# Inverse norms by logarithm, exponential and a Newton step in a fused two-layer attention block, with a new order of the stages

## The diff under test

- The inverse norms, so far one power on GpSimd for each tile, become a logarithm and an exponential of minus half of it on ACT, and one Newton step of three operations on DVE. ACT's exponential now comes from a table that also has the logarithm; this table is loaded once more at the start, after the tanh.
- The copy of the transposed queries and keys, so far one ACT copy of 1024 columns, becomes two of 512: queries on ACT, keys on DVE.
- The host lays tokens, pair tiles, the output weights and the output out so that each partition's transfer is one longer run; the weights `wo` and `w2` come in one transfer for each layer.
- The layer norm of the tokens goes in four steps of two sequences, not two of four.
- TensorE issues 12 products of ones (512 columns) at three points ahead of a wait: 2 and 7 before the transposes of tiles 4 and 7, 3 before the gate blocks of group 2. For this, each stage takes its bank ahead of its other waits.
- Nearly all turns and many banks are new.

```diff
+FILL = {"qk_transposed": {4: 2, 7: 7},
+        "gate_blocks": {2: 3}}
...
-    "k_squares": [74, 80, 87, 95, 113, 116, 123, 127],
-    "k_rotary": [78, 85, 92, 101, 124, 128, 135, 142],
-    "squares_summed": [79, 86, 94, 102, 125, 130, 136, 143],
-    "inverse_norms": [39, 45, 52, 58, 69, 74, 79, 85],
...
+    "squares_summed": [69, 95, 102, 111, 137, 143, 150, 155],
+    "norm_roots": [65, 88, 94, 102, 120, 127, 133, 138],
+    "newton": [73, 97, 107, 113, 140, 146, 152, 158],
...
-                sp.dma_start(XC[0:SEQ, b, :], ctx_t[b].rearrange("b s d -> s b d")).then_inc(s_in[i], 16)
-                sp.dma_start(XC[SEQ:P, b, :], x[b].rearrange("b s d -> s b d")).then_inc(s_in[i], 16)
+                sp.dma_start(XC[:, b, :], tokens[:, b, :]).then_inc(s_in[i], 16)
...
+            def fill(stage, i, bk):
+
+                for _ in range(FILL.get(stage, {}).get(i, 0)):
+                    nc.tensor.matmul(bank[bk][:, :], ones[:, :], ones[:, None, :].to_broadcast([P, 4, P]),
+                                     start=True, stop=True)
...
+            EXPONENTIAL = "natural_log_exp_and_others"
...
+            def norm_roots(j):
+                act_on.wait_ge(A["ss"], j + 1)
+                table_for(EXPONENTIAL)
+                act.activation(rl[:, j % 2, :], ss[:, j, :], ACT.Ln).then_inc(A["ln"], 1)
+                act_on.wait_ge(A["ln"], j + 1)
+                act.activation(rn[:, j, :], rl[:, j % 2, :], ACT.Exp, scale=-0.5).then_inc(A["y0"], 1)
...
-            def qkT_out(j):
+            def qT_out(j):
                 act_on.wait_ge(s_S, PAIRS)
-                act_on.wait_ge(A["f"], j + 1)
+                act_on.wait_ge(A["fq"], j + 1)
                 act_on.wait_ge(A["sc"], j - 1)
-                b = BANK["qk_transposed"][j]
-                act.activation(FT[:, j % 2, :, :], banks[:, b:b + 2, :].rearrange("p a n -> p (a n)"),
-                               ACT.Copy).then_inc(A["fe"], 1)
+                act.activation(FT[:, j % 2, 0:4, :], bank[BANK["qk_transposed"][j]][:, :], ACT.Copy).then_inc(A["fe"], 1)
...
+            def newton(j):
+
+                y, h = rn[:, j, :], rh[:, j % 2, :]
+                dve_on.wait_ge(A["y0"], j + 1)
+                dve.tensor_tensor(h, y, y, ALU.mult).then_inc(A["nw"], 1)
+                dve_on.wait_ge(A["nw"], 3 * j + 1)
+                dve.scalar_tensor_tensor(h, h, -0.5, ss[:, j, :], ALU.mult, ALU.mult).then_inc(A["nw"], 1)
+                dve_on.wait_ge(A["nw"], 3 * j + 2)
+                dve.scalar_tensor_tensor(y, h, 1.5, y, ALU.add, ALU.mult).then_inc(A["nw"], 1)
+
+            def kT_out(j):
+                dve_on.wait_ge(s_S, PAIRS)
+                dve_on.wait_ge(A["f"], j + 1)
+                dve_on.wait_ge(A["sc"], j - 1)
+                dve.tensor_copy(FT[:, j % 2, 4:8, :], bank[BANK["qk_transposed"][j] + 1][:, :]).then_inc(A["fk"], 1)
...
-            def inverse_norms(j):
-                pool_on.wait_ge(A["ss"], j + 1)
-                pool.tensor_tensor(rn[:, j, :], ss[:, j, :], mhb[:, 0:16], ALU.pow).then_inc(A["rn"], 1)
-
```

More of the change, by code:

```diff
@@ L59 @@
[L59 to L85, removed]
@@ new lines @@
+    "x_centred": [2, 3, 11, 13],
+    "cross_weights_high": [1, 2, 3, 6, 7, 11],
+    "key_weights_low": [6, 9],
+    "cross_weights_low": [3, 4, 5, 8],
+    "x_normalised": [4, 5, 14, 15],
+    "kv_transposed": [0, 1, 8, 29],
+    "kv_high": [4, 5, 13, 29],
+    "kv_low": [7, 8, 17, 37],
+    "keys": [7, 9, 10, 11, 12, 13, 14, 16, 34, 42, 43, 44, 45, 46, 48, 60],
+    "keys_out": [15, 16, 17, 18, 19, 20, 21, 28, 32, 38, 39, 41, 42, 43, 44, 54],
+    "queries": [2, 3, 4, 5, 35, 36, 37, 49],
+    "queries_out": [8, 9, 10, 12, 33, 34, 35, 45],
@@ new lines @@
+    "values": [6, 17, 18, 19, 20, 21, 22, 23, 24, 25, 26, 27, 32, 33, 40, 41],
+    "values_evac": [19, 22, 23, 24, 25, 26, 27, 28, 29, 30, 31, 32, 41, 42, 47, 48],
+    "bias_gated": [18],
+    "layer_tables": [16],
+    "scores": [15, 28, 30, 31, 47, 64, 71, 72],
+    "maxima": [20, 21, 35, 36, 38, 39, 40, 43, 51, 52, 64, 66, 72, 74, 75, 77],
+    "exps": [26, 27, 30, 31, 36, 37, 46, 48, 51, 52, 59, 64, 67, 69, 70, 71],
+    "reciprocals": [33, 34, 44, 45, 49, 50, 54, 56, 57, 62, 70, 71, 76, 80, 81, 83],
@@ new lines @@
+    "probs_normalised": [17, 18, 19, 20, 21, 22, 23, 24, 25, 27, 30, 31, 34, 36, 37, 38],
+    "probs_transposed": [38, 39, 50, 51, 52, 53, 56, 59, 61, 65, 73, 75, 86, 87, 89, 90],
+    "probsT_out_even": [40, 47, 53, 55, 56, 68, 81, 84],
+    "probsT_out_odd": [46, 53, 55, 60, 65, 78, 91, 93],
+    "values_mixed": [54, 55, 62, 69, 70, 78, 91, 92],
+    "mixed_out": [49, 50, 58, 63, 66, 72, 85, 87],
+    "cross_out": [57, 58, 74, 76, 77, 81, 94, 95],
+    "add_bias": [9, 10, 11, 12],
+    "cross_added": [58, 79, 86, 99],
@@ new lines @@
+    "x1_rstd": [26, 35, 40, 49],
+    "x1_normalised": [61, 82, 89, 103],
+    "shift_zeros": [59],
+    "layer_weights_high": [22, 23, 24, 25, 75, 76, 77, 78],
+    "layer_weights_low": [13, 14, 15, 16, 39, 41, 44, 45],
+    "y_transposed": [63, 80, 88, 102, 127, 128, 140, 141],
+    "hT_high": [57, 74, 83, 95, 114, 116, 125, 126],
+    "hT_low": [63, 85, 92, 106, 132, 135, 144, 145],
+    "q_product": [66, 83, 93, 103, 130, 136, 143, 145],
+    "k_product": [67, 84, 96, 104, 131, 137, 144, 147],
@@ new lines @@
+    "value_product": [68, 85, 97, 111, 135, 138, 146, 148],
+    "q_rotary": [67, 88, 98, 109, 134, 139, 148, 151],
+    "q_squares": [62, 82, 89, 99, 118, 122, 130, 135],
+    "k_squares": [60, 79, 90, 98, 117, 121, 129, 134],
+    "k_rotary": [68, 90, 100, 110, 136, 141, 149, 154],
+    "squares_summed": [69, 95, 102, 111, 137, 143, 150, 155],
+    "norm_roots": [65, 88, 94, 102, 120, 127, 133, 138],
+    "newton": [73, 97, 107, 113, 140, 146, 152, 158],
+    "q_rotated": [28, 42, 51, 56, 65, 67, 73, 78],
@@ new lines @@
+    "k_rotated": [29, 43, 50, 55, 66, 70, 74, 77],
+    "q_scaled": [32, 47, 52, 57, 68, 71, 76, 79],
+    "k_scaled": [33, 46, 54, 58, 69, 72, 75, 80],
+    "values_out": [61, 80, 91, 105, 123, 124, 131, 132],
+    "qk_transposed": [79, 98, 107, 112, 142, 150, 151, 153],
+    "qT_out": [73, 92, 101, 106, 128, 136, 137, 141],
+    "kT_out": [84, 101, 112, 119, 147, 156, 162, 164],
+    "local_scores": [82, 100, 109, 114, 149, 152, 154, 156],
+    "maxima_f": [87, 104, 114, 121, 153, 159, 165, 167],
@@ new lines @@
+    "scores_shifted": [94, 105, 115, 122, 157, 161, 166, 168],
+    "exps_f": [86, 97, 104, 108, 139, 140, 144, 146],
+    "exps_summed": [96, 108, 118, 124, 160, 163, 169, 170],
+    "probs_normalised_f": [48, 53, 59, 62, 81, 82, 83, 84],
+    "probs_transposed_f": [99, 106, 115, 119, 155, 157, 162, 163],
+    "probsT_out_f": [93, 100, 107, 111, 142, 143, 148, 149],
+    "values_mixed_f": [101, 108, 116, 121, 158, 159, 165, 166],
+    "outT_out": [96, 103, 109, 112, 145, 147, 150, 151],
+    "out_product": [105, 110, 118, 124, 160, 161, 167, 168],
@@ L124 @@
+    "residual": [116, 117, 126, 127, 171, 172, 175, 176],
+    "mlp_shifted": [113, 125, 164, 170],
+    "mlp_stats": [120, 129, 173, 178],
+    "mlp_rstd": [61, 64, 86, 88],
+    "mlp_bias": [60, 63, 85, 87],
+    "mlp_normed": [123, 131, 174, 179],
+    "mlp_transposed": [117, 129, 169, 174],
+    "mlp_normed_out": [110, 115, 152, 154],
+    "mlp_split": [125, 133, 177, 181],
     "gate_blocks": [120, 132, 171, 176],
@@ L126 @@
     "third_blocks": [123, 134, 173, 178],
-    "gelu": [109, 115, 145, 147],
-    "mlp_gated": [116, 126, 160, 163],
+    "gelu": [113, 119, 153, 155],
+    "mlp_gated": [128, 138, 180, 183],
     "mlp_down": [126, 139, 175, 179],
-    "mlp_residual": [118, 129, 162, 164],
+    "mlp_residual": [130, 142, 182, 184],
 }
 BANK = {
[L135 to L138, removed]
@@ L150 @@
[L150 to L157, removed]
+    "kv_transposed": [0, 1, 1, 5],
+    "keys": [2, 3, 4, 5, 1, 0, 5, 5, 2, 4, 2, 0, 4, 2, 2, 7],
+    "queries": [1, 0, 2, 1, 5, 4, 2, 4],
+    "values": [0, 0, 1, 4, 0, 1, 4, 0, 5, 4, 0, 5, 5, 4, 2, 3],
@@ new lines @@
+    "scores": [2, 2, 0, 6, 0, 2, 4, 2],
+    "probs_transposed": [5, 4, 5, 2, 4, 3, 6, 5, 0, 0, 0, 7, 3, 6, 5, 3],
+    "values_mixed": [2, 5, 4, 5, 0, 4, 6, 3],
+    "cross_out": [2, 6, 7, 0],
+    "y_transposed": [6, 2, 7, 6, 7, 0, 0, 6],
+    "q_product": [4, 2, 6, 6, 7, 3, 0, 2],
+    "k_product": [6, 4, 3, 1, 3, 2, 6, 7],
+    "value_product": [0, 7, 1, 6, 7, 6, 3, 0],
+    "qk_transposed": [0, 6, 6, 0, 2, 0, 6, 4],
+    "local_scores": [0, 2, 0, 6, 4, 2, 2, 0],
+    "probs_transposed_f": [1, 3, 0, 3, 6, 4, 6, 0],
@@ L158 @@
+    "values_mixed_f": [1, 3, 0, 3, 6, 4, 6, 0],
+    "out_product": [2, 3, 0, 3, 6, 4, 6, 0],
+    "mlp_shifted": [3, 3, 4, 0],
+    "mlp_transposed": [3, 3, 6, 0],
+    "gate_blocks": [6, 6, 6, 0],
+    "linear_blocks": [0, 1, 4, 1],
+    "third_blocks": [7, 0, 1, 4],
+    "mlp_down": [7, 0, 1, 4],
 }
@@ L393, in _ @@
                 sp.dma_start(W1raw[:, l, :], w1[l]).then_inc(s_mw[l], 16)
[L394 to L396 removed]
```

(96 more changed lines are left out.)

160 lines of the change are left out of this document (54 added, 106 removed), and 4 rows, old and new, of the table A.

## The program it belongs to

```python
# cross-attention, 16 heads of 64; keys and values of context and tokens (128 keys)
xn, ln = layer_norm(ctx), layer_norm(x)
q = (ln @ Wq) * 64 ** -0.5
k, v = split(concat([xn, ln], 1) @ Wkv)
x = x + tanh(g_xattn) * (softmax(mask(q @ k.T)) @ v @ Wout + bout)
# two layers, applied to the normalised x; 8 heads of 64, windows of 64 tokens
for layer in range(2):
    h = shift_token(y)
    q, k, v = split(h @ wqkv)
    q, k = l2norm(q) * q_scale, l2norm(k) * k_scale      # 1 / norm for each token and head
    q, k = rotary_xpos(q, k)
    y = y + softmax(causal(8 * q @ k.T)) @ v @ wo
    h = layer_norm(shift_token(y)) @ w1
    a, g = split(h)
    y = y + (a * gelu(g)) @ w2
x = x + tanh(g_ffn) * y
```

## Baseline

| what | us |
|---|---|
| median of 3 runs | 194.63 (193.13 to 194.73) |
| the profiled execution's own time | 196.47 |
| its span on the slowest core | 194.7 |
| TensorE busy | 159.1 |
| DVE busy | 116.5 |
| ACT busy | 105.3 |
| GpSimd (POOL) busy | 115.7 |

### Its profile

The page is one execution under the profiler, slowest core; times in us unless marked ns, Lnnn a source line. Parts: engine busy times, 40 slices in busy tenths (PEclk is TensorE's granted clock), DMA queues, the critical chain, the costliest instruction groups (busy, mean ns, idle before and its releaser), DMA issues.

```text
span 194.7 us, 4455 instructions; the slowest of 8 cores (188.4 to 194.7 us)
## 1 busy us (share of the span) xinstructions
PE 159.1 (82%) x1765; PEld 130.5 (67%) x1765; DVE 116.5 (60%) x280; ACT 105.3 (54%) x281; POOL 115.7 (59%) x105
## 2 busy tenths in 40 slices
PE   7519999999999999979577689969789449988483
PEld 2107988789888877958466468848568347877482
DVE  0738461442678698779688563079946972473521
ACT  2065669989969957265345242627643623635220
POOL 2236435344865993979999932023999999454300
PEclk9955998889999999999999955999966957999879
DMA  3897893000000000110100100000110100000010
GB/s 66 137 285 249 284 290 91 3 0 0 3 3 3 2 0 3 27 27 5 27 3 2 25 6 0 3 0 0 27 30 0 40 13 3 3 0 2 2 30 27
DMA packets 11117, 8.39 MB, mean 43 GB/s; under 512 B 4780, under 2 KB 9688, under 8 KB 11096
## 3 DMA queue, kind: packets, MB, share of 16 engines
q1 hardware_dynamic: 11092, 8.10, 16.4%
q10 hardware_dynamic: 4, 0.00, 0.0%
HBM read 6.79 MB, written 0.26 MB: 36 GB/s over the span
## 4 chain that ended last, share of the span: by engine, by line
PE 42%; POOL 30%; DVE 10%; issue 6%; DMA 4%; ACT 4%; SPq 1%; POOLq 0%; ACTq 0%
POOL rn L1185 10%; POOL qr L1192 9%; POOL qr L1205 7%; PE bank L432 6%; PE bank L433 5%; PE bank L434 5%; DMA raw<-in_wq 4%; PE bank L502 4%; PE bank L629 3%; PE bank L513 3%; PE bank L699 3%; PE bank L528 2%; DVE V1x L938 2%; PE bank L640 2%; POOL Pf L1218 2%
## 5 line engine op out<-in xcount | busy, mean ns | idle before, releaser
L1159 POOL TENSOR_TENSOR Pr<-Pr,rc 128x512 f32<-128x512 f32 x16 | 16.5, 1043 | 16.7 <-DVE rc L962 16.7
L1192 POOL TENSOR_TENSOR qr<-rab 128x512 f32<-128x512 f32 x16 | 20.4, 1280 | 9.3 <-DVE rab L1007 9.2
L770 ACT ACTIVATE Pr<-bank,mx 128x128 f32<-128x128 f32 x64 | 22.8, 404 | 2.5 <-DVE mx L958 2.5
L1185 POOL TENSOR_TENSOR rn<-ss,mhb 128x16 f32<-128x16 f32 x8 | 23.3, 2913 | 0.5
L1007 DVE TENSOR_TENSOR rab<-bank,RT 128x1024 f32<-128x1024 f32 x16 | 19.3, 1216 | 2.5 <-PE bank L434 1.6
L1205 POOL TENSOR_TENSOR qr<-qr,rn 128x512 f32<-128x512 f32 x16 | 16.5, 1044 | 0.6
L432 PE MATMUL bank<-kvh,XWh 128*128 128x512 f32 (+1 forms) x32 | 13.1, 409 | 4.3 <-DVE kvl L926 4.3
L770 ACT ACTIVATION_READ_ACCUMULATOR Pr<-bank,mx 128x1 f32 x64 | 15.6, 244 | 0.0
L958 DVE TENSOR_REDUCE mx<-bank 128x4 f32<-128x512 f32 x16 | 10.4, 681 | 7.3 <-PE bank L502 7.3
L586 PE MATMUL bank<-pack,qr 128*128 128x128 f32 x64 | 10.1, 297 | 5.1 <-POOL qr L1205 5.1
L832 ACT ACTIVATE FT<-bank 128x1024 f32<-128x1024 f32 x8 | 8.2, 1024 | 9.8 <-PE bank L586 9.8
(11 more groups left out here) (141 smaller groups left out, 474.1 us busy)
## 6 DMA issues: line engine op xcount, KB each, us to landing
raw<-in_wqkv SPq DMA_DIRECT2D x2, 768.0 KB, 6.2
raw<-in_wkv SPq DMA_DIRECT2D x4, 256.0 KB, 8.0
VX<-V SPq DMA_DIRECT2D x16, 64.0 KB, 2.2
W1raw<-in_w SPq DMA_DIRECT2D x2, 341.0 KB, 6.8
pack<-in_pack SPq DMA_DIRECT2D x1, 552.0 KB, 11.6
raw<-in_wq SPq DMA_DIRECT2D x2, 256.0 KB, 8.9
Wout<-in_wout SPq DMA_DIRECT2D x1, 512.0 KB, 10.9
Wo<-in_wo SPq DMA_DIRECT2D x2, 256.0 KB
```

Of the source, the lines that this page charges most:

```text
L770: last = act.activation(Pr[:, n % PR_RING, c, :], sv[:, c, :], ACT.Exp, bias=mx[:, n, c:c + 1], accum_out=sm[:, n, c:c + 1])
L1159: pool.tensor_tensor(p, p, rc[:, n, :, None].to_broadcast([P, 4, KEYS]), ALU.mult).then_inc(s_pn, 1)
L1185: pool.tensor_tensor(rn[:, j, :], ss[:, j, :], mhb[:, 0:16], ALU.pow).then_inc(A["rn"], 1)
L1192: pool.tensor_tensor(qr[:, j % 2, w, :, :].rearrange("p h (s d) -> p h s d", s=2), cos, sin, ALU.add).then_inc(A[to], 1)
```

## Expected

GpSimd was taken to bound layer attention, with DVE next. Gains of 2.5 + 4.2 + 1 us, less some 2 us for waits, plus about 1 us at the start: about 7 us, so 187.5 us, range 183 to 192.5 us.

## Measured

The edit saved 5.5% of the run time.

The changed kernel takes 185.66 us (median of 4 runs, 184.05 to 187.38) against 194.68 us for the kernel before beside it: a ratio of 0.945 (95% interval 0.937 to 0.953); the two medians differ by 9.0 us. In some executions the four cores of one die run at a lower granted clock and take longer (here 187.20 and 187.38 us); medians count them, ratios and intervals leave them out, and the kernel with norms and layout in the old order has too few others for an interval. In the profiled execution the spans of the cores are 177.9 to 182.3 us (before: 188.4 to 194.7 us).

What follows compares the result with a forecast made beforehand.

Steps and rivals of the forecast that it cites:

- GpSimd sets the pace in layer attention, and DVE is next: Layer attention, 75 to 111 and 134 to 166 us: GpSimd busy 32.62 and 31.00 us, DVE 28.43 and 22.65 us.
- The first stretch: Layer attention from 75 to 111 us: claimed to fall from 36 to about 33.5 us, counted as 2.5 us.
- the second by 4.2 us: Layer attention from 134 to 166 us: claimed to fall from 32 to about 28 us, counted as 4.2 us.
- DVE gets 1.3 us more for each tile: DVE, each pair tile: a 512-column copy (676 ns) and three Newton operations (about 203 ns each), 5.1 us for four tiles.
- The clamp is slow only beside the long power: DVE's clamp on 16 columns, 468 ns on average: if slow only beside GpSimd's power, another 1 us comes back.
- The wide copy in two halves: ACT's 1024-column copy (1024 ns) becomes two of about 0.6 us side by side, worth 0.4 us where the chain crosses it.
- The longer chain from the sum of squares to the scaled queries: Norm steps on ACT and DVE before the queries are scaled: added waits take some 2 us off the gain.
- The longer runs of the input and the new order of the start: Start of the kernel: input in longer runs and reordered start together give about 1 us.
- The products of ones: TensorE's 12 filler products: cost at most what they fill, may keep up the second stretch's clock, where it was 0.79.
- The way to the other side: DVE becomes a tighter bound than GpSimd, reordered cross-attention loses a few microseconds: about 197 us; slower by over 1%: chance 0.05.

## Review

### Why the prediction was right, and where its sum was not

The forecast was 187.5 us with a range of 183 to 192.5 us; the kernel took 185.66 us, faster by 9.0 us by the medians, and by 5.5% by the ratio (0.945), where some 7 us were forecast.

**The main cause.** The power on GpSimd, 2.9 us for each of eight pair tiles, left the chain. With the power put back into the changed kernel it took 196.07 us, a ratio of 1.015 to the kernel before; without it 185.66 us, a ratio of 0.945. How much of this comes depends on where the steps of the replacement stand. With the Newton step directly behind the sum of squares the changed kernel took 191.82 us (0.987). With the new norms alone in the old order the kernel took 195.96 us (1.014) where the steps stood behind each other in the queues of DVE and ACT, one logarithm behind a copy that waited for TensorE, and 187.83 us (0.971) where they were a few places apart. The new order, with its banks and what came with it, gives the rest: 182.27 us against 187.21 us for the old order with the same norms, layout and single copy, of which some 3 us remain between cores of a like granted clock.

**GpSimd sets the pace in layer attention, and DVE is next.** Right. GpSimd was 32.62 of 36 us busy, and its share of the chain fell from 30% to 4%; DVE's rose from 10% to 28%, and DVE was 32.47 us busy in the same 36 us afterwards. But DVE's busy time alone does not set the time: with the copy of the keys taken off it again, 0.69 us for each tile, the kernel took 0.942 of the time before, not measurably less than 0.945.

**The first stretch falls by 2.5 us and the second by 4.2 us, to what DVE has to do.** The first held: with the new norms alone in the old order, their steps a few places apart, the time from the first rotary product to layer 0's last residual fell from 62.2 to 59.3 us, 2.9 us less (core 6). The second did not come from the norms: from there to the last residual it took 48.9 us for 49.8 us, 0.9 us less. TensorE still waited 4.6 us there for GpSimd's normalised probabilities (before 6.6 us). Only in the new order, where that wait is gone, did this stretch fall to 44.8 us.

**DVE gets 1.3 us more for each tile: a copy of 676 ns and three operations of 203 ns.** The mechanism was right, the size of one term too small. The copy took 685 ns. The Newton operations took 390, 372 and 176 ns from 64 to 114 us, 0.94 us together in place of 0.61, so a tile costs DVE 1.6 us. The price had been taken from a reciprocal with one operand in SBUF.

**The clamp is slow only beside the long power, and another 1 us comes back.** This step failed. The clamp on 16 columns still took 417 ns with the power gone (before 468). The power had not slowed it before either: the 468 ns were three clamps of 0.22 to 0.23 us and one of 1.20 us, and this one ran beside GpSimd's rotary sums, before the power of its tile began. The lines are in the last section.

**The wide copy in two halves is worth 0.4 us where the chain crosses it.** This step failed: with one copy on ACT the kernel took 0.942 of the time before, with two halves 0.945. No gain of the split can be measured. Whether the chain won something that DVE, with 0.69 us more for each tile, paid for is not shown.

**The longer chain from the sum of squares to the scaled queries costs some 2 us.** This is the term that was mis-sized in both directions. It is not a price of the norms but one of the queues: with the Newton step directly behind the sum of squares the kernel took 191.82 us, 4% more, with 4.4 us of DVE waiting for ACT; in the changed order DVE has other work in between, and its waits on core 3 show none for the exponential. The forecast took the waits as a constant, and so missed that the same arithmetic is worth anything from 1.4% slower to 2.9% faster in the old order. (The slower one was as fast as the kernel before at a like granted clock, 194.8 us on a core at 0.886 against 194.7 us at 0.887; the 1.4% goes with more cores at that clock.)

**The longer runs of the input and the new order of the start give about 1 us.** Too small. The layout alone made the old kernel 1.7% faster (0.983, 0.978 to 0.988). On top of the new norms at spread places it showed no gain (187.21 us, against 187.83 us without it on another chip). There four of the eight cores had a granted clock of 0.90, where those norms alone had 0.925 to 0.953; whether that is why the two don't add is not settled.

**The new order got nothing in the sum beside that.** This is what the forecast left out. It read busy times in two stretches and asked how far each could shrink; the order moved work between stretches. The first rotary product came at 61.9 us in place of 74.2, among the cross-attention, and the last stretch, from layer 0's last residual to the last one, fell from 49.8 to 44.8 us. In the time of the kernel the new order was worth 182.27 us against 187.21 us on one chip.

**The products of ones cost at most what they fill, and may keep the clock up.** The first half holds, the second showed no clear sign: without them the kernel took 0.940 of the time before, and the granted clock of 134 to 166 us was 0.75 to 0.89 on three cores without them and 0.84 to 0.95 with them.

**The way to the other side: DVE, with more work in a strict order, becomes a tighter bound than GpSimd was, some 197 us.** The time came, at 195.96 us, with the norms alone in the old order, but by another way: DVE was not too full, it stood still for the exponentials, 7.1 us in all, and longest, 2.6 us, where ACT had put the logarithm behind a copy that waited for TensorE. In the changed kernel it did not come because the steps are spread.

So a sum of 7 us stood close to 9 us partly by luck. The order's part, 3 to 5 us, was missing; most of the second stretch's 4.2 us came only with that order; the 2 us for waits were taken off where DVE has no such wait; and the clamp's 1 us, and the split copy's 0.4 us beside the sum, did not come.

### What to carry to other kernels

When work moves from one engine's queue to a chain over two others, the first question is not what the operations cost but what stands beside them in the queues: two operations of 0.22 us on ACT and three of 0.2 to 0.4 us on DVE cost 6 to 8 us more where they followed each other directly (191.82 against 185.66 us, and 195.96 against 187.83 us, the second pair with a lower clock in its share). Put other work between the steps of such a round trip, and keep a step from standing behind a copy that waits for a third engine. Try a swap at more than one place before calling it useless, and price an engine's relief by the next fullest engine, not by the busy time removed.

### What the runs showed of the hardware

**A small DVE operation can wait for a whole GpSimd operation.** The timeline of DVE in the kernel after, core 3, and that of GpSimd:

```profile
69.55 0.58 DVE L1075 TENSOR_TENSOR rh<-rn 128x16 f32<-128x16 f32 x1
70.17 0.96 DVE L1077 SCALAR_TENSOR_TENSOR rh<-rh,ss 128x16 f32<-128x16 f32 x1
71.16 0.18 DVE L1079 SCALAR_TENSOR_TENSOR rn<-rh,rn 128x16 f32<-128x16 f32 x1
```

```profile
70.06 1.04 POOL L1219 TENSOR_TENSOR Pr<-Pr,rc 128x512 f32<-128x512 f32 x1
71.42 2.04 POOL L1261 TENSOR_TENSOR qr<-qr,rn 128x512 f32<-128x512 f32 x2 [0.32 <-DVE rn L1079]
```

The second Newton operation began at 70.17 us, within GpSimd's product that ran from 70.06 to 71.10 us, and ended at 71.13 us: 0.96 us for 16 columns. With GpSimd idle the next one took 0.18 us, and with the new norms alone in the old order, at spread places, all three took 0.16 to 0.18 us on average. The slow clamp of the kernel before is the same case (core 0): it ended at 106.08 us, with GpSimd's two rotary sums (106.06 us), and the power began after it, at 106.16 us.

```profile
104.88 1.20 DVE L1025 TENSOR_SCALAR ss<-ss 128x16 f32<-128x16 f32 x1
```

```profile
103.55 2.51 POOL L1192 TENSOR_TENSOR qr<-rab 128x512 f32<-128x512 f32 x2
```

The Trainium skill, page "SBUF — State Buffer", section "Who interferes with whom", states that a DVE operation with both inputs in SBUF contends with a GpSimd operation that reads SBUF, as does a tensor_scalar or copy in a two-port mode, and of the latter that the engine that comes first keeps the shared ports for its whole instruction while the other blocks. The trace agrees, with these 0.96 us against 0.18 us, and with the clamp's 1.20 us against 0.22 us.

**A power on GpSimd costs by the column.** In the kernel before, core 3, it took 553 ns for 1 column, 701 ns for 2, 1035 ns for 4 and 2909 ns for 16, while a product of 512 columns takes 1042 ns. From 4 to 16 columns that is (2909 - 1035) / 12 = 156 ns a column.

**The logarithm and the exponential share one table load.** ACT loads a table 5 times after (1283 ns each), 4 times before, the first at the start in both; the one that is new lies at 4.9 us (core 6), ahead of the first weights, and the logarithms between exponentials cost no further one. A logarithm of 16 columns took 0.21 us, the exponential 0.22 us. The Trainium skill, page "ScalarE: Activation LUTs", section "Table sets: the hidden batching unit", lists a table set that has both functions; the count of loads agrees.
